# Feed-forward of two layers with tokens in columns: weights stationary, products not turned

**Profile.** The page is one execution under the profiler, slowest core; times in us unless marked ns, Lnnn a source line. Parts: engine busy times, 40 slices in busy tenths (PEclk is TensorE's granted clock), DMA queues, the critical chain, the costliest instruction groups (busy, mean ns, idle before and its releaser), DMA issues. The chain is left out here.

```text
span 2235.7 us, 42128 instructions
## 1 busy us (share of the span) xinstructions
PE 1939.8 (87%) x15723; PEld 1373.5 (61%) x15723; DVE 1609.9 (72%) x3055; ACT 1241.2 (56%) x2103; POOL 970.1 (43%) x961
## 2 busy tenths in 40 slices
PE   3389999999999987799999998999999976957568
PEld 3346566666665654487777777777878863534445
DVE  3377777868788755688899999898888965533354
ACT  0166666666666633387777776676777852212222
POOL 0156757666667551386666668433334100000000
PEclk7699999999999997699999999999999988977879
DMA  1300000000000004554445544444443500015500
GB/s 49 79 26 16 14 14 27 14 14 14 15 27 1 1 17 131 42 126 113 120 112 123 123 110 100 102 109 101 115 111 101 144 1 1 0 48 137 128 0 7
DMA packets 83075, 141.66 MB, mean 63 GB/s; under 512 B 25680, under 2 KB 63656, under 8 KB 78156
## 3 DMA queue, kind: packets, MB, share of 16 engines
q1 hardware_dynamic: 78566, 120.18, 22.5%
q10 hardware_dynamic: 4326, 19.02, 3.1%
HBM read 111.43 MB, written 27.75 MB: 62 GB/s over the span
## 5 line engine op out<-in xcount | busy, mean ns | idle before, releaser
L1048 DVE CUSTOM_DVE_ANT_0 attn_prob<-attn_score,heads_bias 100x1444 f32<-100x1444 f32 x256 | 424.2, 1657 | 101.5 <-PE attn_score L843 99.2
L971 ACT ACTIVATE attn_prob<-attn_prob,attn_nmax 100x1444 f32<-100x1444 f32 x256 | 383.9, 1499 | 146.6 <-DVE attn_nmax L1048 139.8
L1366 POOL TENSOR_TENSOR attn_acc<-attn_acc,attn_z 121x400 f32<-121x400 f32 (+2 forms) x352 | 366.0, 1040 | 67.8 <-ACT attn_z L1529 19.7
L853 PEld LDWEIGHTS attn_ring<-k_ident,attn_prob 100*121 100x121 f32 (+1 forms) x3072 | 375.4, 191 | 27.3 <-issue 6.2
L853 PE MATMUL attn_ring<-k_ident,attn_prob 100*121 100x100 f32 (+1 forms) x3072 | 374.4, 273 | 0.1
L1522 ACT ACTIVATE attn_z<-attn_score,attn_bias 121x400 f32<-121x400 f32 (+2 forms) x416 | 246.2, 592 | 225.5 <-PE attn_score L1403 222.5
L1414 PE MATMUL attn_av<-attn_z,attn_V 121*128 121x400 f32 (+2 forms) x832 | 352.6, 509 | 0.0
L1403 PE MATMUL attn_score<-attn_Q,attn_kT 128*121 128x400 f32 (+2 forms) x832 | 349.6, 503 | 3.3 <-DVE attn_rm L1591 3.2
L1591 DVE SCALAR_TENSOR_TENSOR attn_rm<-attn_score,attn_bias,attn_rm 121x400 f32<-121x400 f32 (+2 forms) x384 | 242.7, 632 | 122.4 <-ACT attn_z L1522 118.7
L784 POOL TENSOR_TENSOR attn_pT<-attn_pT,heads_GT 121x400 f32<-121x400 f32 x216 | 221.0, 1040 | 144.4 <-ACT attn_pT L964 144.1
L964 ACT COPY attn_pT<-attn_ring 121x400 f32<-121x400 f32 x408 | 197.9, 489 | 96.1 <-PE attn_ring L853 86.4
(11 more groups left out here) (422 smaller groups left out, 2769.5 us busy)
## 6 DMA issues: line engine op xcount, KB each, us to landing
heads_stack<-keyparts SPq DMA_DIRECT2D x192, 270.8 KB
keyparts<-heads_kparts SPq DMA_DIRECT2D x16, 1083.0 KB, 5.5
heads_keys<-ctxT ACTq DMA_DIRECT2D x14, 722.0 KB, 8.1
attn_kT<-ctxT SPq DMA_DIRECT2D x10, 722.0 KB, 9.6
attn_V<-in_ctx SPq DMA_DIRECT2D x10, 665.5 KB
ctxT<-attn_ctxT SPq DMA_DIRECT2D x8, 722.0 KB, 3.2
attn_ctx<-in_ctx SPq DMA_DIRECT2D x8, 665.5 KB
heads_Q<-queries SPq DMA_DIRECT2D x16, 225.0 KB
```

Of the source, the lines that this page charges most:

```text
L853: i_ = nc.tensor.transpose(ps[0:kc, x * T:(x + 1) * T], prob[:, s % NP, c0:c0 + kc], ident[0:T, 0:T])
L971: nc.scalar.activation(p, p, ACT.Exp, bias=nmax[:, n % 2, h_:h_ + 1], scale=-1.0, accum_out=den[:, n % 2, h_:h_ + 1]).then_inc(prob_ready, 1)
L1048: v.tensor_tensor_reduce(prob[:, s % NP, :], s_ps[0:T, 0:S2], bias[n % 2][:], 1.0, FLT_MAX, ALU.add, ALU.min, nmax[:, n % 2, h_:h_ + 1]).t ...
L1366: nc.gpsimd.tensor_tensor(a[0:kc, :], a[0:kc, :], zz[0:kc, c, :], ALU.add).then_inc(summed, 1)
```

**Old kernel.**

| | before |
|---|---|
| time, median of 3 runs | 2235.57 us (2235.03 to 2235.73) |
| time of the profiled execution | 2237.64 us, span 2235.7 us |
| PE busy | 1939.8 us (87%) in 15,723 matmuls |
| DVE / ACT busy | 1609.9 us (72%) / 1241.2 us (56%) |
| feed-forward of layer 2 | 1859.8 to 1985.8 us: PE busy 113.6, DVE 62.7, ACT 35.7 us; no DMA |
| feed-forward of layer 3 | 2145.3 to 2231.1 us: PE busy 82.0, DVE 46.5, ACT 27.2 us; no DMA |

**Reference program.**

```python
# layer 2: 32 experts of width 64, 8 of them chosen per token, and a shared part of width 128
topk_idx, topk_w = _gate(x, gate_w, gate_bias)
g = einsum('th,eih->eti', x, expert_gate)
u = einsum('th,eih->eti', x, expert_up)
outs = einsum('eti,ehi->eth', silu(g) * u, expert_down)
...
final = (gathered * topk_w[:, :, None]).sum(1)
shared = _mlp(residuals, shared_gate, shared_up, shared_down)
return final + shared
# layer 3: 8 experts of width 192, 2 chosen, at most 512 tokens each
h = einsum('ecd,edf->ecf', exp_x, c_fc)
a, g = split(h, 2, axis=-1)
exp_out = einsum('ecf,efd->ecd', silu(a) * g, c_proj)
...
out = (gathered * w).reshape(N, TOP_K, d).sum(axis=1)
# both
x = x + tanh(g_ffn[n]) * ffn_n(layernorm(x))
```

**Change tried.** For layers 2 and 3 `ffn_columns` takes the place of `ffn`. A unit is now 128 rows of the hidden width (two experts of 64 for layer 2, or 64-row pieces of the 192 for layer 3): 17 units for layer 2, 12 for layer 3. The weights (128 x 128) are stationary, and the tokens stream in two halves of 400 columns, so a unit has two steps. The product comes out with the hidden width on the partition and is the moving operand of the down product as it stands; that gathers over all units in one bank for each half. At the end each half is turned once and added to `X`. There is no loop and no extra first half. The gates are turned to (experts x 800), stored to DRAM, and read back once for each unit, every half unit's row repeated on 64 partitions; four buffers hold them. Layer 3's first weights are loaded as two tiles (`fa`, `fg`) in place of one, in rows of 192 instead of 384 elements.

```diff
--- before.py
+++ after.py
@@ -2163,6 +2163,103 @@
 
 
 
+def ffn_columns(nc, K, kind, XT, gates, wa, wg, down, n_units, per, side="left"):
+
+
+
+    E = gates.shape[-1]
+    gated_units, cols, steps, NS_, NHID = E * per // 2, 4 * T, 2 * n_units, 4, 4
+    X, ident, gate = K["X"], K["ident"], K["gate"][0:T, 4 + kind:5 + kind]
+    g_dram = nc.dram_tensor(f"gates{kind}", [E, B * T], F32, kind="Internal").ap()
+    with Scope(nc, f"ffn{kind}", side) as s:
+        gT, G = s.sb("gT", [E, B * T]), [s.sb(f"G{i}", [P, B * T]) for i in range(NS_)]
+        sg, h = [s.sb(f"act{i}", [P, cols]) for i in range(2)], [s.sb(f"h{i}", [P, cols]) for i in range(NHID)]
+        oT = s.sb("oT", [P, B * T])
+        a_ps, g_ps, o_ps, t_ps = s.banks("a", 2), s.banks("g", 2), s.banks("o", 2), s.banks("t", 2)
+        t_full, gT_ready, stored = s.sem("gates_turned"), s.sem("gT_ready"), s.sem("gates_stored")
+        loaded = [s.sem(f"G{i}_loaded") for i in range(NS_)]
+        up_full, act_ready, h_ready, h_gated = s.sem("up_full"), s.sem("act_ready"), s.sem("h_ready"), s.sem("h_gated")
+        down_done, out_full, oT_ready, x_full = s.sem("down_done"), s.sem("out_full"), s.sem("oT_ready"), s.sem("x_full")
+        with nc.Block() as block:
+
+            @block.sync
+            def _(sp):
+                sp.wait_ge(gT_ready, 2)
+                sp.dma_start(g_dram, gT[:]).then_inc(stored, 16)
+                sp.wait_ge(stored, 16)
+                for u in range(gated_units):
+                    if u >= NS_:
+                        sp.wait_ge(h_gated, 2 * (u - NS_ + 1))
+                    for x in range(2):
+                        src = g_dram[(2 * u + x) // per].rearrange("(a t) -> a t", a=1).broadcast_to([64, B * T])
+                        sp.dma_start(G[u % NS_][64 * x:64 * x + 64, :], src).then_inc(loaded[u % NS_], 16)
+
+            @block.tensor
+            def _(pe):
+                for b in range(B):
+                    i_ = nc.tensor.transpose(t_ps[b // 4][0:E, (b % 4) * T:(b % 4 + 1) * T], gates[:, b, :], ident[0:T, 0:T])
+                    if b % 4 == 3:
+                        i_.then_inc(t_full, 1)
+                for i in range(steps + 2):
+                    if i < steps:
+                        u, x = divmod(i, 2)
+                        if i >= 2:
+                            pe.wait_ge(act_ready, i - 1)
+                        nc.tensor.matmul(a_ps[i % 2][:, 0:cols], wa(u), XT[:, x * cols:(x + 1) * cols], start=True, stop=True)
+                        if i >= 2:
+                            pe.wait_ge(h_ready, i - 1)
+                        nc.tensor.matmul(g_ps[i % 2][:, 0:cols], wg(u), XT[:, x * cols:(x + 1) * cols], start=True,
+                                         stop=True).then_inc(up_full, 1)
+                    if i >= 2:
+                        u, x = divmod(i - 2, 2)
+                        if u < gated_units:
+                            pe.wait_ge(h_gated, i - 1)
+                        else:
+                            pe.wait_ge(h_ready, i - 1)
+                        nc.tensor.matmul(o_ps[x][:, 0:cols], down(u), h[(i - 2) % NHID][:], start=(u == 0),
+                                         stop=(u == n_units - 1)).then_inc(down_done, 1)
+                for x in range(2):
+                    pe.wait_ge(oT_ready, x + 1)
+                    for b in range(4):
+                        i_ = nc.tensor.transpose(t_ps[x][0:T, b * D:(b + 1) * D], oT[:, (4 * x + b) * T:(4 * x + b + 1) * T],
+                                                 ident[:])
+                    i_.then_inc(x_full, 1)
+
+            @block.scalar
+            def _(act):
+                for x in range(2):
+                    act.wait_ge(t_full, x + 1)
+                    nc.scalar.copy(gT[:, x * cols:(x + 1) * cols], t_ps[x][0:E, 0:cols]).then_inc(gT_ready, 1)
+                for i in range(steps):
+                    act.wait_ge(up_full, i + 1)
+                    if i >= 2:
+                        act.wait_ge(h_ready, i - 1)
+                    nc.scalar.activation(sg[i % 2][:], a_ps[i % 2][:, 0:cols], ACT.Silu).then_inc(act_ready, 1)
+                for x in range(2):
+                    act.wait_ge(down_done, steps - 1 + x)
+                    nc.scalar.copy(oT[:, x * cols:(x + 1) * cols], o_ps[x][:, 0:cols]).then_inc(oT_ready, 1)
+
+            @block.vector
+            def _(dve):
+                v = nc.vector
+                for i in range(steps):
+                    u, x = divmod(i, 2)
+                    dve.wait_ge(act_ready, i + 1)
+                    if i >= NHID:
+                        dve.wait_ge(down_done, i - NHID + 1)
+                    hi = h[i % NHID][:]
+                    v.tensor_tensor(hi, sg[i % 2][:], g_ps[i % 2][:, 0:cols], ALU.mult).then_inc(h_ready, 1)
+                    if u < gated_units:
+                        dve.wait_ge(h_ready, i + 1)
+                        dve.wait_ge(loaded[u % NS_], 32 * (u // NS_ + 1))
+                        v.tensor_tensor(hi, hi, G[u % NS_][:, x * cols:(x + 1) * cols], ALU.mult).then_inc(h_gated, 1)
+                for x in range(2):
+                    dve.wait_ge(x_full, x + 1)
+                    xs = X[:, 4 * x:4 * x + 4, :].rearrange("t b d -> t (b d)")
+                    v.scalar_tensor_tensor(out=xs, in0=t_ps[x][0:T, :], scalar=gate, in1=xs, op0=ALU.mult,
+                                           op1=ALU.add).then_inc(out_full, 1)
+
+
 class Feed0:
 
 
@@ -2539,27 +2636,27 @@
                 XN = n_.sb("XN", [T, B, D])
                 normalise(nc, K, "ln2f", XN, XT, side="right")
             route(nc, K, 2, XT, wr[:], gates, self.gb[:], side="right")
-            flat = lambda t, c, n: t[:, c:c + n, :].rearrange("p c f -> p (c f)")
-            units = [(flat(wg, 4 * k, 4), flat(wu, 4 * k, 4), 512 * k, 512, (8 * k, 8 * k + 8)) for k in range(4)]
-            units.append((flat(wg, N, 1), flat(wu, N, 1), N * P, P, None))
-            ffn(nc, K, 2, XT, units, (N + 1) * P, [P] * (N + 1), down, gates, "right")
+            ffn_columns(nc, K, 2, XT, gates, lambda u: wg[:, u, :], lambda u: wu[:, u, :], lambda u: down[:, u, :],
+                        N + 1, self.I // 64, "right")
 
 
 def layer3(nc, K, ins, ctxT_dram, names):
     E, F = 8, 192
     with Scope(nc, "L3f") as s:
-        fc, down, wr = s.sb("fc", [P, E, 2 * F]), s.sb("down", [P, E * F // P, D]), s.sb("wr", [P, E])
+        fa, fg = s.sb("fa", [P, E * F]), s.sb("fg", [P, E * F])
+        down, wr = s.sb("down", [P, E * F // P, D]), s.sb("wr", [P, E])
         before = prefetch(nc, s, "ffn", [
-            (fc[:], ins["L3_ffn_c_fc"].rearrange("e d f -> d e f")), (wr[:], ins["L3_ffn_w_gate"]),
+            (fa[:].rearrange("d (e f) -> d e f", e=E), ins["L3_ffn_c_fc"][:, :, 0:F].rearrange("e d f -> d e f")),
+            (fg[:].rearrange("d (e f) -> d e f", e=E), ins["L3_ffn_c_fc"][:, :, F:2 * F].rearrange("e d f -> d e f")),
+            (wr[:], ins["L3_ffn_w_gate"]),
             (down[:], ins["L3_ffn_c_proj"].rearrange("e f d -> (e f) d").rearrange("(c p) d -> p c d", p=P))])
         layer3_attention(nc, K, ins, ctxT_dram)
         arrived(nc, before)
         gates, XT, XN = s.sb("gates", [T, B, E]), s.sb("XT", [P, B * T]), s.sb("XN", [T, B, D])
         normalise(nc, K, "ln3f", XN, XT)
         route(nc, K, 3, XT, wr[:], gates)
-        units = [(fc[:, 2 * k:2 * k + 2, 0:F], fc[:, 2 * k:2 * k + 2, F:2 * F], 2 * k * F, 2 * F, (2 * k, 2 * k + 2))
-                 for k in range(E // 2)]
-        ffn(nc, K, 3, XT, units, E * F, [P] * (E * F // P), down, gates)
+        ffn_columns(nc, K, 3, XT, gates, lambda u: fa[:, u * P:(u + 1) * P], lambda u: fg[:, u * P:(u + 1) * P],
+                    lambda u: down[:, u, :], E * F // P, F // 64)
 
 
 def flamingo(nc, ins, out):
```

**Forecast.** The prediction took TensorE to bound both feed-forward stages, which would take 76.6 and 56.3 us, 79 us less together; 2235.6 - 79 + 1 for shorter packets gives about 2157 us, range 2149 to 2170.

**Outcome.** Faster: a run takes 3.6% less time than it did.

| | before | after |
|---|---|---|
| time, median | 2235.65 us (2235.03 to 2241.66, 4 runs) | 2155.45 us (2150.13 to 2159.33, 4 runs) |
| ratio after / before | | 0.9637, 95% interval 0.9618 to 0.9656 |
| span of the profiled execution | 2235.7 us | 2153.3 us |
| layer 2: routing's last product (the gates) to the last addition to `X` | 1857.1 to 1985.8: 128.7 us | 1858.0 to 1935.1: 77.1 us |
| layer 3: the same | 2142.8 to 2231.25: 88.4 us | 2091.2 to 2148.45: 57.2 us |

The kernel is 3.6% faster, and all of it lies in the two stages: they are 82.8 us shorter, and the span is 82.4 us shorter.

The account below looks back on a forecast made before the run.

Parts of the forecast that it names:

- What bounds the stages: Feed-forward of layers 2 and 3: TensorE sets the length and hardly waits, three 400-column matmuls making a step of 2.03 us.
- The sum of the steps: Both feed-forwards: 34 steps, 69.1 us, and 24 steps, 48.8 us; with start and tail 76.6 and 56.3 us.
- The trip of the gates: Start of each stage: gates to DRAM and back in 8 to 9 us, mostly filled by three first halves at low clock.
- the 5 us added: Start of each stage: what the gates' way to DRAM and back adds to the sum of the steps.
- The shorter packets: Loads of layer 3's feed-forward weights, after layer 2: twice as many, shorter packets may cost 1 us.
- The way to slower: Gate reads in both stages: at only 55 GB/s, 28 gated units take 7.45 us each, 95 us more, 2252 us; slower 0.02.

**Why the prediction was right.**

The prediction was 2157 us (2149 to 2170), and 2155.45 us were measured.

**What bounds the stages.** It said that TensorE is the limit and would hardly wait. It waited 1.7 us in layer 2's feed-forward and 2.3 us in layer 3's, and otherwise a matmul of 400 columns started every 0.67 us. VectorE used 1.15 and ScalarE 0.51 us of each step of 2.02 us.

**Main cause: TensorE has less of its own work to do, and no longer stands for the copies of turned products.** The two stages fell from 217.1 to 134.3 us, 82.8 us, and the rest of the span stayed (2018.6 and 2019.0 us). With each of TensorE's instructions counted at its distance to the next start at the upper clock level, its own work in the two stages fell from 182.7 to 121.4 us, 61.3 us:
- Fuller array, 32.7 us. A matmul of 400 columns costs 0.67 us with 100 stationary columns and with 128. With the array filled to 100 again and the units raised from 29 to 38, the stages took 37.6 us more; the exact share of 8.12 units is 32.7 us.
- No turning of products, 20.0 us. There were 232 transposes at 0.086 us. With as many put back into the kernel after, their copies off the path, the stages took 24.6 us more, but those stream 128 columns at 0.11 us each where the old ones streamed 100; the 20.0 us are read from the trace of the kernel before.
- No ninth first half, 12.5 us. Left away alone in the kernel before, with the loops written out, it shortened the stages by 15.5 us, of which 2.6 us are waits for copies that shrank with it and 0.4 us are not explained.
- Against that come 4.4 us for turning the gates and the result. What is left, 0.5 us, is rounding and the higher price of short instructions.

The waits come on top. TensorE stood 19.0 us for copies of turned products in the kernel before, and no such copy is left. So the turning was worth 39 us in all, more than the fuller array. The 19.0 us are read from the trace, and no run takes away the waits alone. TensorE also reaches its first instruction 1.8 and 1.4 us sooner behind the gates, 3.1 us in all. Own work, copies and this make 83.4 us. The starts and ends of the stages, which in the kernel after hold the wait for the gates, took back about 0.6 us.

**The sum of the steps.** Predicted 69.1 and 48.8 us plus 5 us at the start and 2.5 at the end, so 76.6 and 56.3 us from the first instruction of TensorE to the last addition. Measured 76.1 (1859.0 to 1935.1) and 56.1 us (2092.4 to 2148.45). In layer 2 the parts came out as said too: 68.5 us for the steps (34 of 2.016), 5.2 at the start, 2.4 at the end. In layer 3 they were 48.4, 4.7 and 3.0 us, the end longer because the last down product waits 0.5 us for VectorE's product with the gates.

**The trip of the gates.** Predicted 8 to 9 us, nearly covered by three first halves at the low clock. It took 9.2 us to the first down product in layer 2 and 8.7 in layer 3. The cover was not as described: in layer 2 the clock rose at 1864.4, in the second of the three first halves, so they ended sooner and TensorE stood 1.7 us. As the trip decides when the first down product can start, the 5 us added were right all the same. Taking the trip out saved 4.3 us over both stages.

**The gap ahead of each stage, left out.** The prediction counted from TensorE's first matmul and missed that two memsets and a copy stood ahead of it: 2.3 us from the gates to that matmul before, 0.5 and 0.9 us after. That is 3.1 us more gained than it said, and with 0.7 us from the sums it makes the 82.8 us out of the 79 that it forecast.

**The shorter packets.** Predicted to cost 1 us. From the first issue to the first matmul behind the loads were 11.7 us before and 11.8 after. This term was about 0.9 us too large.

**Luck in the total.** The forecast of 2157 us lies 1.6 us above the median, while the saving of the stages was put 3.8 us too low. The profiled executions differ by 82.6 us and the medians by 80.2, since the rest of the kernel moves by microseconds from one execution to the next. That closeness is partly chance.

**The way to slower.** By the prediction the kernel would become slower if one row read 64 times came in at only 55 GB/s. The gates' reads ran at 91 GB/s in the steady state, where they follow the buffers that VectorE frees, and at 263 GB/s while four buffers were being filled; VectorE waited for them once in each stage.

**What to carry to other kernels.**

Where TensorE is the limit, count the columns that stream, not the products: a stationary operand of 100 instead of 128 columns cost the same time here (0.67 us for 400 streamed columns), so put the ragged dimension (tokens in hundreds) on the moving side and the full one on the array. Then look which product comes out in the layout that the next matmul wants, since each transpose that falls away saves TensorE's time even where its copy is hidden, and as much again here where the copy was waited for (20.0 and 19.0 us). When a part of the old kernel is put back to price it, look whether its instructions have the old shape. A loop that prepares the next pass should be asked what it prepares in its last one.

**What the runs showed of the hardware that was not expected.**

After a wait of 2.68 us TensorE was granted the lower clock level, some time after it had started work again; after the 1.68 us that it waits in layer 2 of the kernel after, it was not. The longer wait is in a variant of the kernel after whose stationary weights were 100 columns wide. There the clock rose sooner, so TensorE was through its first halves sooner; the first down product came 9.2 us after the gates' first transpose as before, and TensorE stood 2.68 us instead of 1.68. Its clock in stretches of the start (the wait, and what followed), and the matmuls:

```profile
1861.50:1864.30 2.80, 0.14 (x1) 0.00 (x0) 0.62 (x2) 0.50 (x1) 0.00 (x0) 1.00 0.94 238
1864.30:1865.00 0.70, 0.69 (x2) 0.47 (x3) 0.67 (x2) 0.00 (x0) 0.00 (x0) 1.00 0.91 210
1865.00:1867.70 2.70, 2.70 (x6) 1.27 (x5) 1.41 (x3) 0.00 (x0) 0.00 (x0) 0.56 1.01 242
```

```profile
1864.31 0.94 PE L2221 MATMUL ffn_o<-ffn_h,L2f_down 100*128 100x400 f32 x2 [2.68 <-DVE ffn_h L2257]
1865.09 1.30 PE L2210 MATMUL ffn_a<-L2f_XT,L2f_wg 128*100 128x400 f32 x2
1866.18 1.54 PE L2213 MATMUL ffn_g<-L2f_XT,L2f_wu 128*100 128x400 f32 x2
1867.52 1.45 PE L2221 MATMUL ffn_o<-ffn_h,L2f_down 100*128 100x400 f32 x2
1868.80 0.84 PE L2210 MATMUL ffn_a<-L2f_XT,L2f_wg 128*100 128x400 f32 x2
1869.47 0.83 PE L2213 MATMUL ffn_g<-L2f_XT,L2f_wu 128*100 128x400 f32 x2
```

Four matmuls from 1864.31 took 4.49 us where 2.69 is their price at the upper level: 1.8 us lost. After the idle time of 1.68 us in the kernel after, the clock stayed at 1.00.

This is not the only place. In the attention of the kernel before TensorE waits five times for about 2.8 us between 1080 and 1330 us, and each time the level falls within 1 us of its return. One of the five, the wait and what followed:

```profile
1141.40:1144.20 2.80, 0.01 (x2) 0.04 (x1) 2.80 (x2) 0.45 (x1) 2.50 (x3) 1.00 0.75 157
...
1144.80:1147.00 2.20, 1.89 (x20) 1.07 (x13) 1.31 (x3) 1.34 (x1) 0.00 (x0) 0.50 0.76 168
```

A fall was seen behind a short wait too: of five waits of 1.65 to 1.68 us in the same trace, four left the level at 1.00, and the one that ended at 324.2 us was followed by 0.51 from 325.5 us on. So a longer wait for the gates would have been likely to cost the clock as well, though its length was not varied by itself.

The second thing is how far the time ahead of the change moves: six traces reach the gates of layer 2 at 1854.1, 1855.4, 1857.1, 1858.0, 1858.6 and 1862.4 us by the same work. Up to there the lower clock level was granted for 241, 236, 245, 250, 252 and 253 us in the same order, by the clock records of the traces, and TensorE was busy for 1657 to 1664 us in the same 14,287 matmuls. The later a trace arrives, the more time it spent at the lower level, with one exception among the six. That fits the clock as the source of most of the 8 us, but no run shows it. Parts of this size can only be told by the stages.
